# Graph update stage: expert weights and blank rows in pieces, epsilon on VectorE, a block end without GpSimd's drain

### What is the reference?

```python
x = x + gnn(layernorm(x), edges, edge_weight1)
# gnn: y = silu(concat(h, agg) @ uW1 + ub1) @ uW2 + ub2; returns h + y
x = x + moe(layernorm(x))
# moe: logits = tokens @ router_w.T; rw, re = top_k(softmax(logits), 2); rw /= rw.sum()
#      out = tokens + sum over e of combine[:, e] * (gelu(tokens @ w1[e] + b1[e]) @ w2[e] + b2[e])
```

### Which lines change?

The expert weights are loaded as 16 pieces (one expert of one matrix each, four semaphores in turn) from bin 4 on, every second bin; the blank rows are stored as 8 pieces from bin 11 on, every fourth bin; the biases follow at bin 44. VectorE adds epsilon to the variances, GpSimd only takes the power. The shift and the normalisation come one step earlier. The second fill of the blank rows moves to GpSimd's step 48. The update block is made with `no_gpsimd_drain=True`.

```diff
@@ -139,7 +139,8 @@
             tile_e = sb("tile_e", [1, MOE_TILES], I32)
             tile_off = sb("tile_off", [1, MOE_TILES], I32)
             with ExitStack() as weights:
-                w = {"hi": [], "lo": [], "raw": [], "in": weights.enter_context(nc.semaphore("expert_weights_in"))}
+                w = {"hi": [], "lo": [], "raw": [],
+                     "in": [weights.enter_context(nc.semaphore(f"expert_weights_in{k}")) for k in range(4)]}
                 for m in (1, 2):
                     shape = [P, EXPERTS, KC, D]
                     w["hi"].append(weights.enter_context(nc.sbuf_tensor(f"w{m}_hi_e", shape, F32R)))
@@ -1466,7 +1467,7 @@
         counted_e = sem("counted_e")
         tail_ready = sem("tail_ready")
         tail_stored = sem("tail_stored")
-        block = ctx.enter_context(nc.Block())
+        block = ctx.enter_context(nc.Block(no_gpsimd_drain=True))
         STEPS = BINS + 14
         SEND = 10
@@ -1487,6 +1488,11 @@
         def weight_at(n):
             i = n - 26
+            return i // 2 if 0 <= i < 4 * E and i % 2 == 0 else None
+
+        def weight_due(n):
+
+            i = n - 4
             return i // 2 if 0 <= i < 4 * E and i % 2 == 0 else None
         @block.sync
@@ -1500,15 +1506,20 @@
                 if n >= R:
                     sp.wait_ge(x1_ready, n - R + 1)
                 sp.dma_start(xh_row[0:BIN, r, :], dram["xh_rows"][n * BIN:(n + 1) * BIN, :]).then_inc(xh_in[r], 16)
-                if n == 2 * R:
-
+                i = weight_due(n)
+                if i is not None:
+                    if i >= 4:
+
+                        sp.wait_ge(w["in"][i % 4], 16 * (i // 4))
+                    sp.dma_start(w["raw"][i % 2][:, i // 2],
+                                 t[("L0_ffn_w1", "L0_ffn_w2")[i % 2]][i // 2].rearrange("(c p) n -> p c n", p=P)
+                                 ).then_inc(w["in"][i % 4], 16)
+                if n >= 11 and n % 4 == 3 and n < 11 + 4 * E:
+                    u = (n - 11) // 4
                     sp.wait_ge(blank_set, 2)
-                    sp.dma_start(dram["by_expert"][E * REGION:, :].rearrange("(u p i) n -> p u i n", p=P, i=2), blank[:]
-                                 ).then_inc(spare_stored, 16)
-                if n == 3 * R:
-                    for m, name in enumerate(("L0_ffn_w1", "L0_ffn_w2")):
-                        sp.dma_start(w["raw"][m][:], t[name].rearrange("e (c p) n -> p e c n", p=P)
-                                     ).then_inc(w["in"], 16)
+                    sp.dma_start(dram["by_expert"][E * REGION + u * MOE_TILE:E * REGION + (u + 1) * MOE_TILE, :]
+                                 .rearrange("(p i) n -> p i n", i=2), blank[:, u]).then_inc(spare_stored, 16)
+                if n == BINS - 6:
                     sp.dma_start(w["b2"][:], t["L0_ffn_b2"].rearrange("(o e) n -> o e n", o=1).broadcast_to([P, E, D])
                                  ).then_inc(biases_in, 16)
                     for c in range(KC):
@@ -1523,7 +1534,7 @@
                              ).then_inc(tail_stored, 16)
             sp.wait_ge(tail_stored, 16 * E)
             sp.wait_ge(biases_in, 16 * (1 + KC))
-            sp.wait_ge(spare_stored, 16)
+            sp.wait_ge(spare_stored, 16 * E)
         @block.gpsimd
         def _(pool):
@@ -1553,10 +1564,7 @@
             def normal(b):
                 s, size = BATCHES[b]
-                hold(pool, stats_ready, s + size)
-                nc.gpsimd.tensor_scalar(mv[0:BIN, s:s + size, 1], mv[0:BIN, s:s + size, 1], 1.0, LN_EPS, ALU.mult,
-                                        ALU.add).then_inc(eps_added, 1)
-                pool.wait_ge(eps_added, b + 1)
+                hold(pool, eps_added, b + 1)
                 nc.gpsimd.tensor_tensor(rstd[0:BIN, s:s + size], mv[0:BIN, s:s + size, 1], half[0:BIN, 0:size], ALU.pow
                                         ).then_inc(rstd_ready, 1)
@@ -1577,8 +1585,8 @@
                     nc.gpsimd.iota(blank[:, :, :, D:D + 1], [[2 * MOE_TILE, E], [2, 2], [0, 1]],
                                    base=2 * ROWS + 2 * E * MOE_TILE, channel_multiplier=4,
                                    allow_small_or_imprecise_dtypes=True).then_inc(blank_set, 1)
-                if n == 16:
-                    pool.wait_ge(spare_stored, 16)
+                if n == BINS - 2:
+                    pool.wait_ge(spare_stored, 16 * E)
                     nc.gpsimd.iota(blank[:, :, :, D:D + 1], [[2 * MOE_TILE, E], [2, 2], [0, 1]],
                                    base=2 * ROWS, channel_multiplier=4,
                                    allow_small_or_imprecise_dtypes=True).then_inc(blank_set, 1)
@@ -1628,7 +1636,7 @@
                     nc.scalar.activation(node_rows[0:BIN, :, D:D + 1],
                                          ids[0:BIN, :].rearrange("p (b o) -> p b o", o=1), ACT.Copy
                                          ).then_inc(first_named, 1)
-                b = batch_at(n, 9)
+                b = batch_at(n, 8)
                 if b is not None:
                     s, size = BATCHES[b]
@@ -1639,8 +1647,7 @@
                                              ).then_inc(h2_ready, 1)
                 i = weight_at(n)
                 if i is not None:
-                    if i == 0:
-                        act.wait_ge(w["in"], 16 * 2)
+                    act.wait_ge(w["in"][i % 4], 16 * (i // 4 + 1))
                     nc.scalar.activation(w["hi"][i % 2][:, i // 2], w["raw"][i % 2][:, i // 2], ACT.Copy
                                          ).then_inc(w_hi_ready, 1)
             act.wait_ge(shifted, 1)
@@ -1804,7 +1811,7 @@
                     q = g % R
                     dve.wait_ge(x1_ready, g + 1)
                     nc.vector.bn_stats(st6[0:BIN, q, :], x1[0:BIN, g % XR, 0:D]).then_inc(stats_part, 1)
-                b = batch_at(n, 8)
+                b = batch_at(n, 7)
                 if b is not None:
                     s, size = BATCHES[b]
                     dve.wait_ge(rstd_ready, b + 1)
@@ -1831,6 +1838,12 @@
                     dve.wait_ge(u_router, 1)
                     nc.vector.tensor_copy(u2[:, :, D:DE], ps_r[:, 0:KC * E].rearrange("p (c e) -> p c e", c=KC)
                                           ).then_inc(u_joined, 1)
+                b = batch_at(n, 5)
+                if b is not None:
+                    s, size = BATCHES[b]
+                    dve.wait_ge(stats_ready, s + size)
+                    nc.vector.tensor_scalar(mv[0:BIN, s:s + size, 1], mv[0:BIN, s:s + size, 1], LN_EPS, None, ALU.add
+                                            ).then_inc(eps_added, 1)
                 b = batch_at(n, 9)
                 if b is not None:
                     set_places(b)
```

### Where does the old version spend its time?

How to read it: one execution, slowest core, us unless ns; L and a number is a source line. 1 busy time by engine, 2 the same in 40 slices (tenths; PEclk the granted TensorE clock), 3 DMA queues, 4 the chain that set the end, 5 groups by cost and what they waited for, 6 DMA issues and landing times. The chain is left out here.

```text
span 2552.8 us, 55644 instructions
## 1 busy us (share of the span) xinstructions
PE 1908.0 (75%) x13030; PEld 1737.7 (68%) x13031; DVE 1885.8 (74%) x5661; ACT 1695.0 (66%) x3530; POOL 1569.6 (61%) x1664
## 2 busy tenths in 40 slices
PE   0001299002999999999999999999999986729980
PEld 0000288002999999999999999999999864529980
DVE  8997287022888888888888888888888755747766
ACT  4431022012899999999999999999999844538860
POOL 0005777745777777777777777777777625745660
PEclk9999999555999999999999999999999998959995
DMA  5000144004433434334343433333333745534548
GB/s 169 0 0 8 31 142 142 19 11 122 114 119 115 117 113 116 118 113 117 117 115 116 115 118 116 111 119 116 116 115 114 93 143 173 158 121 139 157 139 303
DMA packets 172465, 287.14 MB, mean 112 GB/s; under 512 B 36999, under 2 KB 95391, under 8 KB 172116
## 3 DMA queue, kind: packets, MB, share of 16 engines
q0 software_dynamic: 60672, 139.93, 19.8%
q1 hardware_dynamic: 100292, 138.30, 17.9%
q10 hardware_dynamic: 11408, 7.86, 1.0%
HBM read 222.53 MB, written 63.22 MB: 112 GB/s over the span
## 5 line engine op out<-in xcount | busy, mean ns | idle before, releaser
L1142 POOL DMA_INDIRECT landed<-b_rows,dst_row x838 | 828.0, 988 | 246.1 <-issue 218.6
L1274 PE MATMUL ps_z<-w_hi,t_hi 128*128 128x256 f32 x1676 | 547.5, 327 | 0.5 <-DVE t_lo L1351 0.5
L1298 DVE TENSOR_TENSOR node_rows<-node_rows,ps_agg 126x256 f32 x838 | 349.7, 417 | 215.6 <-PE ps_agg L1261 214.7
L1275 PE MATMUL ps_z<-w_lo,t_hi 128*128 128x256 f32 x1676 | 468.9, 280 | 0.0
L1276 PE MATMUL ps_z<-w_hi,t_lo 128*128 128x256 f32 x1676 | 468.3, 279 | 0.0
L1182 ACT ACTIVATE rows<-rows,shift,rstd_m 128x256 f32<-128x256 f32 x838 | 455.4, 597 | 0.0
L1261 PE MATMUL ps_agg<-msgs,onehot 128*126 128x256 f32 x1676 | 430.4, 379 | 0.0
L499 POOL DMA_INDIRECT sorted_edges<-pay,place x245 | 241.8, 987 | 285.5 <-DVE place L857 205.2
L1200 ACT ACTIVATE t_hi<-ps_rt 128x512 fp32r<-128x512 f32 x419 | 250.2, 597 | 125.5 <-PE ps_rt L1249 125.5
L1274 PEld LDWEIGHTS ps_z<-w_hi,t_hi 128*128 128x128 f32 x1676 | 316.1, 189 | 12.5 <-DVE t_lo L1351 0.9
L1275 PEld LDWEIGHTS ps_z<-w_lo,t_hi 128*128 128x128 f32 x1676 | 316.0, 189 | 10.7
(11 more groups left out here) (336 smaller groups left out, 3690.6 us busy)
## 6 DMA issues: line engine op xcount, KB each, us to landing
onehot_t<-tile_words SPq DMA_DIRECT2D x209, 252.0 KB
x_e<-by_expert SPq DMA_DIRECT2D x56, 260.0 KB, 2.8
landed<-b_rows,dst_row POOLq DMA_INDIRECT x838
y_back<-y_rows SPq DMA_DIRECT2D x49, 252.0 KB
xh_rows<-xh_out SPq DMA_DIRECT2D x50, 129.9 KB
xh_row_up<-xh_rows SPq DMA_DIRECT2D x50, 129.9 KB
b_rows<-b_out SPq DMA_DIRECT2D x50, 126.0 KB
u_rows<-u_out SPq DMA_DIRECT2D x50, 126.0 KB
```

The lines of the kernel that those rows point to most:

```text
L1142: nc.gpsimd.indirect_dma_start(landed[r % LAND][:, i, :], None, dram["b_rows"], bass.IndirectOffsetOnAxis(ap=dst_row[:, r, i:i + 1], axis= ...
L1274: pe.matmul(z, t_hi[:, k, i, c, :], w2_hi[:, c, :], start=(c == 0), stop=False)
L1275: pe.matmul(z, t_hi[:, k, i, c, :], w2_lo[:, c, :], start=False, stop=False)
L1298: nc.vector.tensor_tensor(sums, sums, ps_agg[r % 2][0:BIN, i * D:(i + 1) * D] .rearrange("p (o f) -> p o f", o=1), ALU.add).then_inc(added, 1)
```

### What were the times without the change?

| What | us |
|---|---|
| median of 3 runs (lowest, highest) | 2558.06 (2557.22, 2559.05) |
| the profiled execution's own time | 2554.5 |
| its span | 2552.8 |
| update stage: first and last GpSimd instruction start | 2063.5, 2269.5 |
| window 2063 to 2097: PE, DVE, ACT, POOL busy of 34 | 28.1, 20.4, 14.7, 12.3 |
| window 2097 to 2123: the same, of 26 | 11.0, 7.9, 5.8, 7.8 |
| window 2123 to 2235: the same, of 112 | 87.0, 82.4, 63.1, 76.6 |

### What happened to the run time?

About level: a run takes 0.35% less time than it did.

The changed kernel takes 2548.24 us (median of 7 runs, 2544.15 to 2554.44) against 2558.06 us (2555.21 to 2559.79) before: a ratio of 0.9965, 95% interval 0.9954 to 0.9976, so 9.8 us less. The profiled execution took 2544.15 us, its span is 2542.4 us.

The account below looks back on a forecast made before the run. The update stage was taken as paced by the chain between engines, with one row-load hole on the path. Sum: 2558 - 16 (hole) + 2 (bias) + 2 (epsilon) - 1 (normalisation) - 4 (drain) = 2541 us, range 2531 to 2551.

Parts of the forecast that it names:

- the earlier normalisation: Update stage, layer norm one step earlier: predicted to gain about 1 us.
- the drain: Update block's end, 11.8 us from last scatter's end to first expert load: removing GpSimd's drain guessed to save 4 us.
- epsilon: Update stage, epsilon moved from GpSimd to VectorE, on the chain: 12 batches, about 2 us lost.
- the hole: Update stage, row load queued behind bulk weights and bias: VectorE waits 19.0 us in all; 16 us counted as regained.
- The bias load: Update stage, 1 MB in one piece moved to the sixth bin from the end: charged 2 us.
- The way to the other side: Update stage: pieces delay row loads every second bin, 19 us return plus some 7 us, giving 2565 us; slower 0.04.

### Why was the prediction right in direction and wrong in its sum?

The forecast was 2541 us, 17 us faster, with a range of 2531 to 2551 us; measured were 2548.24 us, 9.8 us faster. That this lies in the range is partly luck: one term, the earlier normalisation, was off by 14.7 us and had the wrong sign, and two other errors took back 6.8 us of it, as the drain gave 4.3 us more than guessed and epsilon cost 2.5 us less than charged.

**The main cause of the measured outcome.** Three parts of the change act, two of them large gains. The small pieces, with the biases moved to the stage's end, remove the hole in the row loads and save 14.1 us of the update stage; ending the block without GpSimd's drain saves 8.3 us; but applying the layer norm one step earlier on ScalarE costs 13.7 us, so that little more than the drain's share is left. The number that shows it: with ScalarE's normalisation put back one step later, and nothing else, the kernel took 2530.90 us, a ratio of 0.9908 [0.9893, 0.9923] to before. With the drain alone put back into the changed kernel it took 2555.38 us, a ratio of 0.9999. The stage's figures are of one profiled execution each. Medians of whole kernels agree in size: 17.3 us for the pieces, 7.1 to 8.1 us for the drain, and for the earlier normalisation 17.3 us, or 14.6 us when each kernel is taken as a ratio to the runs of before that belong to it.

**The hole: right on the path, with more behind it than the order in the queue.** The prediction said that VectorE's wait of 15.2 us for a row load, behind 4 MB of weights and the bias on the same queue, lies on the path and that 16 us come back. With only the weights and blank rows in pieces and the biases moved to the end, all else as before, the stage up to the last scatter is 14.1 us shorter, and the whole kernel took 2538.95 us against 2556.21 us. The Trainium skill, DMA: Bandwidth & Descriptors, section on queues, rings and completion order, says that one issuing engine's transfers are consumed in ring order on each DMA engine. In the trace the late row load is issued behind the bulk loads, which agrees, and while the pieces of 256 KB were being loaded VectorE waited for no row load after the stage's start; but most of the delay lies already ahead of the row load's issue. SyncE's issues in the kernel before:

```profile
2096.09 2.17 SPq L1510 DMA_DIRECT2D w_raw<-in_L_ffn_w  x2
2098.30 6.14 SPq L1512 DMA_DIRECT2D b<-in_L_ffn_b  x1
2104.49 6.30 SPq L1515 DMA_DIRECT2D b<-in_L_ffn_b  x2
2110.83 3.62 SPq L1499 DMA_DIRECT2D u_row_up<-u_rows  x1
```

VectorE waits from 2101.25 to 2116.41 us, and the row load is not issued before 2110.83 us, since SyncE spends 12.4 us on the three bias issues. At the stage's end in the changed kernel the same three take 0.38 and 1.05 us. That points to the bulk ahead holding up the issuing engine itself. How much of the 14.1 us comes from cutting the weights and how much from moving the biases was not tried.

**The earlier normalisation: wrong, in sign and size.** The prediction put it down as a gain of about 1 us, without saying where that would come from, and did not ask what ScalarE does at that moment for the others. The five copies that write a batch's normalised rows take 2.55 us. One step earlier they follow directly on VectorE's longest step, and ScalarE's next act_t, the transposed activation that TensorE waits for, comes after them. TensorE idles 2.40 to 3.56 us in one piece there. That wait costs 7.1 us in all. The rest, 6.6 us, is TensorE's clock: around five of the seven such waits its granted clock fell to half, 1.2 GHz of 2.4 GHz (the 10-us stretches read down to 0.66; before, they read 1.00 from 2130 to 2230 us), and where it had fallen the next four products took 1.97 instead of 1.06 us. With idle products put into the wait, the clock stayed at 1.00 and the stage became 6.6 us shorter (by the medians, 9.1 us of 17.3). The Trainium skill, TensorE: Matmul & The Clock Gate, section "HAM oscillation — how this bites in real kernels", tells of a loop in which each wait for a DMA drops the clock, so that each round begins at the half rate; the trace shows the same in those five batches, with ScalarE in the DMA's place, but not in every batch.

**The drain: right in kind, mis-sized.** The prediction took 4 us for it, as a guess, out of the 11.8 us between the last scatter's end and the first expert load. Measured were 8.3 us: 3.5 us are left.

**Epsilon on VectorE: charged too much.** The prediction charged 2 us. With everything as changed except that ScalarE normalises at its old step, the stage is 0.5 us shorter than with the pieces alone, which keep epsilon on GpSimd and the shift at its old step. So the two together cost nothing that shows.

**The bias load: not separated.** 2 us were charged for the 1 MB in one piece near the end. Behind it, 9 us after its issue, stands the one late wait for a row load, 1.1 us. What it costs by itself was not tried; it is inside the 14.1 us, which answer the prediction's 16 less 2.

**The way to the other side** was that the pieces delay row loads all along the stage. They do not: VectorE waits 3.7 us for row loads in all, 2.6 us of it at the stage's start, as before.

**Left open.** A wait of the same length did not always lower the clock. In the changed kernel two waits of 2.40 us were followed by full clock throughout and two by a fall; with the drain put back it was two and two again. The longer waits, 3.49 to 3.64 us, were followed by a fall each time, six times in the two kernels, in one of them only after TensorE had worked again for about 1 us (the first two transposes took 0.41 us, the next two 0.61 us). What decides between equal waits is not shown. Nor is what makes the runs vary: those of the changed kernel spread over 10 us (2544 to 2554), but those of before over 11 us (2550.5 to 2561.8) with no such fall from 2130 to 2230 us in the profiled execution, and those with ScalarE's normalisation at its old step over 4.5 us (2530.4 to 2534.8).

### What carries over to other kernels?

When work moves to an earlier step of a software pipeline, look at what its engine hands to the others right after it: an in-order engine delays every later result by the moved work's length, and if that falls on another engine's longest step the two waits add up on the engine that waits for both. Check the granted clock of TensorE in such a stretch too, since a wait can cost as much again in slower products. When small loads stand behind a bulk load, read also how long the issuing engine takes for its issues. And take each part of a change alone: here one part hid another's 14 us.

### What did the runs show of the hardware that was not expected?

GpSimd's drain at the end of a block with 100 indirect scatters takes 8.3 us after the scatters have landed (11.8 us from the last scatter's end to the next block's first load with it, 3.5 us without). Behind 4 MB of loads, SyncE needed 12.4 us to issue three bias loads that took it 1.4 us elsewhere, and the next row load could only be issued after them. TensorE's granted clock fell to half in a stage in whose 10-us stretches it is busy 6 to 9 us, around waits of 2.40 to 3.64 us for one engine: after all six of 3.49 us and more, and after four of eight of 2.40 us.
